# Last mixer step written out with its second norm in two parts, and the slot logits of six batches computed with the slot vectors stationary

### What does this kernel compute?

```python
tok = einsum('bnp,dp->bnd', patches, w) + b              # image patches, 16x16 at stride 8
h = concat([concat([cls, tok]) + pos, txt])              # (8, 858, 192)

x = layernorm(h)                                         # mixer, hidden size 384
a = silu(causal_conv4(x @ W1 + b1) + conv_b)
g = silu(x @ W2 + b2)
h = h + (a * g) @ Wf + bf

x = layernorm(h)                                         # soft mixture, 64 slots of one expert each
xn, phin = l2norm(x), scale * l2norm(phi)
logits = einsum('bmd,dnp->bmnp', xn, phin)
d = softmax(logits, over the tokens m)                   # dispatch
c = softmax(logits, over the slots n)                    # combine
xs = einsum('bmd,bmnp->bnpd', xn, d)
ys = gelu(xs @ w1[n] + b1[n]) @ w2[n] + b2[n]            # w1: (64, 192, 768), w2: (64, 768, 192)
h = h + einsum('bnpd,bmnp->bmd', ys, c)
```

### Which lines change?

For the batches 0 to 5 the logits are computed the other way round: PHN is stationary in two column ranges of the array, the moving operand is 512 columns of X2T (tiles 0 to 3 in one range, 3 to 6 in the other), ScalarE copies the result to SBUF (into the space of XN), and four transposes bring it back. The embedding of the next batch's second pair is cut in two so that the column maximum is turned between its parts.

The last step is written out. Its third gate product moves from GpSimd to VectorE, softmax work of batch 6 goes between the output products, the second norm of the last batch is done for tiles 0 to 3 and then for tiles 4 to 6, and the logits of tiles 0 to 3 come before the second part. `stay_busy` adds products whose result nobody reads, 24 in all.

```diff
+        HALF_TILES = (0, 3)
+        LT = XN[:, :, :].rearrange("p t n -> p (t n)")[:, 0:4 * P]
...
+        EARLY, LATE = slice(0, 4), slice(4, TILES)
...
-                    for c in range(CT):
+                    for c in range(CT if b + 1 < B else CT - 1):
                         gate(b, c)
...
+                def logits_turned(s):
+
+                    pe.wait_ge(x2t_ready, s * 4 + 4)
+                    wait(pe, xs_ready, s)
+                    for k, rows in ((0, HALF + 1), (1, HALF)):
+                        for h, t0 in enumerate(HALF_TILES):
+                            mm = nc.tensor.matmul(bank(S_BANK)[h * EXP:(h + 1) * EXP, :], PHN[0:rows, k, :], X2T[0:rows, k, t0:t0 + 4, :].rearrange("k t p -> k (t p)"),
+                                                  start=(k == 0), stop=(k == 1), tile_position=(0, h * EXP))
+                    mm.then_inc(turned_done, 1)
+
+                def logits_back(s):
+
+                    pe.wait_ge(lt_kept, s + 1)
+                    for i in range(4):
+                        mm = nc.tensor.transpose(bank(L_BANK)[:, 0:TILES * EXP].rearrange("p (t n) -> p t n", n=EXP)[:, i:i + 4:3, :], LT[:, i * P:(i + 1) * P], ident[:, :])
+                    mm.then_inc(logits_done, 1)
...
-                    if before:
+                    if before and after:
+                        logits_turned(s)
+                    if before and not after:
                         logits(s)
+                        column_turn(s)
                     if after:
                         embed(b + 1, 0)
-                    if before:
+                    if before and after:
+                        logits_back(s)
+                    if after:
+                        embed(b + 1, 1, (0,))
+                    if before and after:
                         column_turn(s)
                     if after:
-                        embed(b + 1, 1)
+                        embed(b + 1, 1, (1,))
                     if before:
                         column_wide(s)
...
+                def stay_busy(n):
+
+                    for _ in range(n):
+                        nc.tensor.matmul(bank(O_BANK[3])[:, 0:P], ident[:, :], ident[:, :], start=True, stop=True)
+
                 last = B - 1
-                inputs(last - 1)
+                s = last - 1
...
+                logits(s)
+                column_turn(s)
+                mixer_out(last, 0)
+                column_wide(s)
+                mixer_out(last, 1)
+                inputs(s)
+                mixer_out(last, 2)
+                inputs_turn(s)
+                mixer_out(last, 3)
                 turn2(last, 0)
+                turn2(last, 1)
+                pe.wait_ge(xt_kept, last)
+                logits(last, 0, range(0, 2))
+                logits(last, 1, range(2, 4))
                 pe.wait_ge(mo_used, B * 4)
-                turn2(last, 1)
-                inputs_turn(last - 1)
+                stay_busy(4)
                 turn2(last, 2)
-                pe.wait_ge(xt_kept, last)
-                logits(last, 0, (0, 1))
                 turn2(last, 3)
-                for q in range(1, 4):
-                    logits(last, q, range(2 * q, min(2 * q + 2, TILES)))
+                logits(last, 2, range(4, 6))
+                logits(last, 3, range(6, TILES))
+                stay_busy(3)
                 column_turn(last)
+                stay_busy(3)
                 column_wide(last)
+                stay_busy(7)
                 inputs(last)
+                stay_busy(2)
                 inputs_turn(last)
+                stay_busy(5)
...
+                def keep_turned(s):
+                    act.wait_ge(turned_done, s + 1)
+                    nc.scalar.activation(LT, bank(S_BANK), ACT.Identity).then_inc(lt_kept, 1)
...
+                def last_gate(b, c):
+                    dve.wait_ge(c_silu, b * CT + c + 1)
+                    dve.wait_ge(g_silu, b * CT + c + 1)
+                    img = AG[:, c, 0:RUN * ROWS].rearrange("k (t p) -> k t p", t=RUN)
+                    nc.vector.tensor_tensor(img, img, tiles_of(CV[:, c, :]), ALU.mult).then_inc(ag_ready, 1)
...
                 last = B - 1
+                s = last - 1
...
+                column_max(s)
+                last_gate(last, 2)
+                column_top(s)
+                row_shift(s)
+                column_shift(s)
+                keep_out(last, 0)
+                count2(last, 0, 1)
+                column_sum(s)
+                keep_out(last, 1)
+                count2(last, 2, 3)
+                scale2(last, EARLY, len2a)
+                column_rec(s)
+                norm2_(last, EARLY, root2a, len2a)
+                keep_xt(s)
+                keep_out(last, 2)
+                keep_out(last, 3)
                 count2(last, 4, 5)
                 count2(last, 6)
-                scale2(last)
-                norm2_(last)
-                column_rec(last - 1)
-                keep_xt(last - 1)
+                scale2(last, LATE)
+                norm2_(last, LATE)
+                combine_scale(s)
                 column_max(last)
```

More of the change, by code:

```diff
@@ L231, in build @@
         logits_done, col_max, col_turned, col_top, col_diag, col_wide, col_kept = (sem(n) for n in ("logits_done", "col_max", "col_turned", "col_top", "col_diag", "col_wide", "col_kept"))
+        turned_done, lt_kept = sem("turned_done"), sem("lt_kept")
+        len2a, root2a = sem("len2a"), sem("root2a")
         row_max, cs_ready, ce_exp, row_sum, ce_ready = (sem(n) for n in ("row_max", "cs_ready", "ce_exp", "row_sum", "ce_ready"))
@@ L471, in _, with embed @@
             def _(pe):
-                def embed(b, q):
+                def embed(b, q, ks=(0, 1)):
                     if q < 2:
@@ L477, in embed @@
                         wait(pe, g_silu, b * CT)
-                    for k in range(2):
+                    for k in ks:
                         t = 2 * q + k
@@ L486, in embed @@
                                                       start=(c + r == 0), stop=(c + r == CH))
-                    mm.then_inc(emb_done, 1)
+                    if ks[-1] == 1:
+                        mm.then_inc(emb_done, 1)
                 def turn1(b, q):
@@ L633, in _ @@
                 pe.wait_ge(wr_ready, 1)
-                for b in range(B):
-                    before, after = b > 0, b + 1 < B
+                for b in range(B - 1):
+                    before, after = b > 0, True
                     s = b - 1
@@ L677, in _ @@
                         combine_turn(s // 2)
+                def stay_busy(n):
+                    for _ in range(n):
+                        nc.tensor.matmul(bank(O_BANK[3])[:, 0:P], ident[:, :], ident[:, :], start=True, stop=True)
                 last = B - 1
-                inputs(last - 1)
+                s = last - 1
+                mixer_in(last, 0, 0)
+                mixer_in(last, 0, 1)
+                mixer_in(last, 1, 0)
+                turn2(s, 0)
+                turn2(s, 1)
+                mixer_in(last, 1, 1)
+                turn2(s, 2)
+                turn2(s, 3)
+                mixer_in(last, 2, 0)
+                mixer_in(last, 2, 1)
+                logits(s)
[7 more added lines that the diff above has]
+                mixer_out(last, 3)
                 turn2(last, 0)
+                turn2(last, 1)
+                pe.wait_ge(xt_kept, last)
+                logits(last, 0, range(0, 2))
+                logits(last, 1, range(2, 4))
                 pe.wait_ge(mo_used, B * 4)
-                turn2(last, 1)
-                inputs_turn(last - 1)
+                stay_busy(4)
                 turn2(last, 2)
-                pe.wait_ge(xt_kept, last)
-                logits(last, 0, (0, 1))
                 turn2(last, 3)
-                for q in range(1, 4):
-                    logits(last, q, range(2 * q, min(2 * q + 2, TILES)))
+                logits(last, 2, range(4, 6))
+                logits(last, 3, range(6, TILES))
+                stay_busy(3)
                 column_turn(last)
+                stay_busy(3)
                 column_wide(last)
+                stay_busy(7)
                 inputs(last)
+                stay_busy(2)
                 inputs_turn(last)
+                stay_busy(5)
                 def first(g):
@@ L789, in root1_, with root2_ @@
                     nc.scalar.activation(rs1[:, tiles], mv1[:, tiles, 1], ACT.Sqrt, bias=eps).then_inc(done, 1)
-                def root2_(s):
-                    act.wait_ge(len2, s * 3 + 2)
-                    nc.scalar.activation(sq2[:, :], sq2[:, :], ACT.Sqrt).then_inc(root2, 1)
+                def root2_(s, tiles=slice(0, TILES), measured=len2, done=root2):
+                    act.wait_ge(measured, (s * 3 if measured is len2 else 0) + 2)
+                    nc.scalar.activation(sq2[:, tiles], sq2[:, tiles], ACT.Sqrt).then_inc(done, 1)
                 def norm1_(b, tiles=range(TILES)):
@@ L906, in _ @@
                     gate_silu(b, 2)
```

(80 more changed lines are left out.)

### What did one profiled run look like?

One profiled execution on the slowest core, in us unless ns is written; L12 is line 12 of the kernel. 1 busy time (PEld: TensorE's weight loads), 2 busy tenths in 40 slices (PEclk: granted clock), 3 DMA queues, 4 the chain that ended last, 5 costly groups with the idle time before them and its releaser, 6 DMA issues.

```text
span 556.4 us, 7818 instructions
## 1 busy us (share of the span) xinstructions
PE 467.4 (84%) x3028; PEld 367.6 (66%) x3028; DVE 287.7 (52%) x755; ACT 212.3 (38%) x350; POOL 163.7 (29%) x185
## 2 busy tenths in 40 slices
PE   5779999999999999999999988788666755658961
PEld 5669879989999989999999977743221212212461
DVE  0785595795785795785776887241010101101254
ACT  2455463674684584683673663121000000000000
POOL 5355513522532532343250250032213032030300
PEclk9979999999999999999999988569888979777987
DMA  6880200200200200200000576219999999999447
GB/s 203 287 358 2 84 1 0 85 2 1 83 2 2 83 1 1 84 1 1 2 0 2 220 300 246 85 31 410 408 403 406 418 400 420 401 400 406 185 128 255
DMA packets 23056, 94.70 MB, mean 170 GB/s; under 512 B 4143, under 2 KB 7984, under 8 KB 18026
## 3 DMA queue, kind: packets, MB, share of 16 engines
q1 hardware_dynamic: 19186, 90.43, 42.0%
q10 hardware_dynamic: 1784, 3.36, 1.8%
q0 software_dynamic: 2048, 0.41, 0.4%
HBM read 88.51 MB, written 5.27 MB: 169 GB/s over the span
## 4 chain that ended last, share of the span: by engine, by line
PE 53%; DMA 20%; DVE 13%; ACT 4%; issue 4%; SPq 3%; ACTq 0%; POOL 0%; DVEq 0%
DMA STAGE<-in_ew 17%; PE PS L485 15%; PE PS L522 9%; PE PS L535 9%; PE PS L707 4%; PE PS L565 3%; PE PS L564 2%; DVE CV L1020 2%; DMA XN<-in_cls 2%; PE PS L583 2%; DVE XN L1054 2%; PE PS L762 2%; PE PS L733 2%; SPq L268 1%; PE PS L596 1%
## 5 line engine op out<-in xcount | busy, mean ns | idle before, releaser
L485 PE MATMUL PS<-Wt,XD 128*122 128x192 f32 x528 | 89.6, 328 | 0.0
L485 PEld LDWEIGHTS PS<-Wt,XD 128*122 128x122 f32 x528 | 85.2, 185 | 0.7
L1020 DVE SCALAR_TENSOR_TENSOR CV<-PS,CHAN,CV 128x857 f32<-128x857 f32 (+2 forms) x72 | 79.8, 1108 | 7.2 <-ACT CV L819 5.2
L433 POOL TENSOR_TENSOR AG<-AG,CV 128x732 f32<-128x732 f32 x24 | 51.0, 2125 | 104.9 <-ACT CV L830 104.9
L707 PE MATMUL PS<-STAGE,XPD 128*32 128x384 f32 x384 | 58.4, 636 | 27.8 <-DMA STAGE<-in_ew 26.7
L1229 DVE COPY HS<-PS 128x384 f32<-128x384 f32 x8 | 4.5, 558 | 120.1 <-PE PS L707 120.1
L294 POOL DMA_DIRECT2D YB<-YS x56 | 30.1, 545 | 116.7 <-ACT YS L950 116.5
L733 PE MATMUL PS<-STAGE,HG 128*32 128x384 f32 x384 | 48.9, 529 | 15.1 <-DMA STAGE<-in_ew 14.0
L535 PE MATMUL PS<-Wf,AG 128*122 128x192 f32 (+1 forms) x336 | 60.8, 335 | 0.0
L707 PEld LDWEIGHTS PS<-STAGE,XPD 128*32 128x32 f32 x384 | 16.6, 138 | 65.4 <-DMA STAGE<-in_ew 38.3
L535 PEld LDWEIGHTS PS<-Wf,AG 128*122 128x122 f32 (+1 forms) x336 | 56.2, 192 | 0.1
(11 more groups left out here) (135 smaller groups left out, 824.5 us busy)
## 6 DMA issues: line engine op xcount, KB each, us to landing
STAGE<-in_ew SPq DMA_DIRECT2D x63, 1152.0 KB, 21.3
X<-in_xp SPq DMA_DIRECT2D x7, 1134.0 KB, 5.2
out<-H SPq DMA_DIRECT2D x4, 504.0 KB
out<-H ACTq DMA_DIRECT2D x4, 504.0 KB
STAGE<-in_ew SPq DMA_DIRECT2D x2, 576.0 KB, 18.2
YB<-YS POOLq DMA_DIRECT2D x56, 6.0 KB, 5.2
X<-in_xp SPq DMA_DIRECT2D x1, 753.5 KB, 6.9
H<-in_txt SPq DMA_DIRECT2D x1, 672.0 KB, 6.9
```

The source lines that it names most:

```text
L433: nc.gpsimd.tensor_tensor(img, img, tiles_of(CV[:, c, :]), ALU.mult).then_inc(ag_ready, 1)
L485: mm = nc.tensor.matmul(bank(E_BANK[q])[0:ROWS, k * D:(k + 1) * D], XD[:, c, j, a:a + ROWS], Wt[:, c, r, :], start=(c + r == 0), stop=(c + ...
L1020: nc.vector.scalar_tensor_tensor(out=cv[:, d:SEQ], in0=wide(U_BANK[c])[:, 0:SEQ - d], scalar=CHAN[:, c, k:k + 1], in1=cv[:, d:SEQ], op0=AL ...
```

### How fast was the old version?

| what | value |
| --- | --- |
| median of three runs | 556.97 us |
| the profiled execution: its own time, its span | 558.24 us, 556.4 us |
| TensorE busy, share of the span | 467.4 us, 84% |
| VectorE, ScalarE, GpSimd busy | 52%, 38%, 29% |
| step of a middle batch, 194 to 239 us | 45.00 us, TensorE busy 44.80, VectorE 34.58, ScalarE 29.42; granted clock 1.00 |
| 326 to 364 us, last step's end and the last batch | 38.00 us, TensorE busy 29.58; granted clock 0.69; DMA share 0.50 |
| 364 to 400 us, first experts | TensorE busy 30.85 of 36.00 us; granted clock 0.85; DMA share 0.74 |
| 400 to 500 us, experts | 408 GB/s, DMA share 1.02 |
| GpSimd, the gate product of 732 columns (L433) | 2125 ns each, 24 of them |
| VectorE, a product or difference of 448 columns (L1078) | 0.62 us |
| ScalarE, keeping two turned tiles (L838) | 1.07 us for two of them, one after the other |
| data rate of slices 26 to 28 of 40 (348 to 389 us) | 85, 31, 410 GB/s |

### What was predicted before the run?

Bound by TensorE in the steps, then by the serial chain to the first expert group's end. Savings of 4 + 6.5 + 3 = 13.5 us gave 543.5 us, range 538 to 551.

### Did it help?

New time over old: 0.9743, so faster.

The changed kernel takes 543.37 us (median of four runs, 541.23 to 544.52) against 556.94 us (median of four): a ratio of 0.9743, 95% interval 0.9719 to 0.9767. That is 13.6 us less. The profiled execution has a span of 541.8 us, against 556.4.

What follows compares the result with a forecast made beforehand.

Steps and rivals of the forecast that it cites:

- the turned logits: Logits in each of six steps: 3.07 us becomes about 2.1 plus 0.44 for four transposes, saving 0.5 to 0.9, some 4 us.
- overlap in the last batch: Last batch: output products, slot inputs, norm, turning and four tiles' logits overlap; last logits end 6.5 us sooner after input products.
- the clock behind it: Last logits to first expert group's end: fillers keep the clock up, saving 4 to 5 us, of which 3 counted.
- the middle term: Last batch: the 6.5 us for overlap, last logits ending about 23 us after the input products instead of 29.7.
- The strongest way to a slower kernel: Steps and last batch: ranges don't overlap (5.5 us lost), clock stays low, fillers cost 4 us: 561 us; slower had chance 0.03.
- the gate product: Last step: VectorE takes about 1 us instead of 2.1, so output products begin 5 us behind input products, not 6.5.

### Why was the prediction right, and which step of it was wrong?

The kernel took 543.37 us where 543.5 was forecast, 13.6 us less than before. The forecast added up 4 us for the turned logits, 6.5 us for overlap in the last batch and 3 us for the clock behind it, and the total was right. What it said of the middle term was wrong, and that the errors of its terms cancel is luck.

**The main cause is TensorE's clock in the last step and the last batch.** In the kernel before the granted clock is 0.67 on average between the end of the last input products and the end of the first expert group, a stretch of 46.9 us, and 0.91 in the same stretch of 37.4 us after. With nothing changed but 38 products with unused results in TensorE's gaps, in the old order, the clock was 1.00, the stretch took 36.1 us, and the kernel 547.1 us instead of 558.4 on the same chip (ratio 0.981). Of these 10.8 us, 6.1 lie ahead of the end of the last logits, 2.4 between them and the first group, and 2.25 in the group. Filled gaps alone, in the old order, can thus take more off this stretch (10.8 us) than the whole change did (9.45 us). What is gained in the stretch mostly reaches the end, because the weight stream stands nearly still until the first group frees its slots: from there to the end it is 183.4 us before and 183.1 after. In the ten traces that rest is 180.6 to 183.4 us, so a gain can shrink or grow by up to 2.8 us behind the stretch.

**Turned logits, forecast 0.5 to 0.9 us in each of six steps, about 4 us: right in size, though its rows gave less.** The step is bound by TensorE, which is busy for 44.8 of 45.0 us before and after (a window of 45 us is a little longer than a step, 40.3 us). The forecast took the rate at which the slot inputs run in two column ranges (seven products of 192 columns in 1.51 us) and got 2.1 us for four products of 512 columns. The same rate gives 2.3, which with 0.44 us for the way back leaves only 0.3 us a step, 2 us in all. Eight records of 512 columns took 1.87 us; at the embedding's 4.11 us for 24 records of 192 columns they would take 3.65 one after another, so the two column ranges run side by side, and nearly in half the time. Four transposes add 0.44 us. Together that is 2.31 us instead of 3.07. From one batch's logits to the next it is 0.65 us less, and the changed kernel with only these logits put back took 546.87 us, 3.5 us more. The Trainium skill, in TensorEngine Tiling (Array Packing), section When to Use Tiling, names this very exchange of stationary and streaming operand, with two column ranges, where the streaming dimension is at most 64; by that rule, the trace agrees (1.87 us against 3.65). The strongest way to a slower kernel that the forecast named, that the ranges would not overlap, did not come about.

**The last batch's overlap, forecast 6.5 us: the step that failed.** The prediction said that output products, slot inputs, norm, turning and four tiles' logits "now overlap, so that the last logits end about 23 us after the input products instead of 29.7". They ended 25.0 us after them, 4.75 us gained, and overlap was not needed for it: the old order with its gaps filled ended them after 23.6 us, and the new order with its gaps filled after 22.5. The row of the old logits (0.44 us for two records) already was one at the lower clock, against 0.22 at the higher one; the prediction counted the clock only behind them. With both orders at 1.00, the new one ended the first group only 1.2 us sooner (by an estimate some 2 us, if the 0.95 us of fillers in its chain are left out). What the new order mainly does, as far as these runs show, is close gaps in which the clock falls: alone, without fillers and with the old logits, it made the kernel 6.9 us faster (550.21 against 557.15), and its last logits ran at 0.22 us for two records. With the second norm of the last batch in one part again, TensorE waited 3.15 us, the rows behind ran at half the clock, and the changed kernel took 551.6 us. How much the overlap brings at the full clock without any filler stays open.

**The rest, forecast 3 us of a possible 4 to 5 for the clock behind the last logits: too small.** It was 4.7 us: 2.45 us in the chain from the last logits to the first group and 2.25 us in that group. Part of the middle term was lost to the clock as well: it fell behind the logits of batch 6 after the change too, so that the first twelve records of the output products took 4.2 us instead of 2.2. VectorE needed 1.46 us for the gate product, not the 1 us assumed. The middle term was 1.75 us too large and this one 1.7 us too small, which made the total look better than its parts. Besides, the changed kernel's trace was already 1 us ahead when the first turned logits began, where nothing had been changed.

**The terms do not add up, because they buy the same thing.** Against 556 to 557 us of the old kernel on the same chips, all with the old logits: 24 fillers alone, in the old order, gained 9.4 and 9.0 us in two tests; the new order alone 6.9; both 9.3. Whoever tests the fillers by taking them out of the changed kernel finds 2.4 us and the new order seems to carry the gain; whoever adds them to the old kernel finds four times that.

What stays open: 24 fillers in the old order gave executions of 545 to 556 us, and only the lower clock of the longer ones was seen in a trace; why one execution keeps the clock and the next doesn't was not shown. The changed kernel with and without its fillers is the same program up to the first of them, and there too the first twelve records of the output products took 4.20 us in one trace and 3.77 in the other. The Trainium skill, in TensorE: Matmul & The Clock Gate, section What's actually happening, says that the full clock is granted for recent activity, and that the same kernel can differ from run to run in when it comes, since the observation is not tied to the program. No run here could show that mechanism; these differences fit it.

### What carries over to other kernels?

Before a serial stretch is reordered for overlap, look at the granted clock of each of its windows: where rows of TensorE take twice their usual time, fill the gaps ahead of them with products nobody reads, and measure again; that may give most of the gain. Judge parts of a change that feed the same resource by adding each alone to the old kernel and by taking each from the new one, since the two answers can differ fourfold, as 9.4 and 2.4 us did here. A product of 64 moving columns that reloads 128 stationary ones each time is worth turning round when two column ranges can run at once and the way back is a few transposes.

### What did the runs show of the hardware?

The clock fell here in a stretch whose gaps were short. In the kernel before, TensorE worked for 0.91 us of the 3.43 us ahead of the last step's output products, with no single idle time over 1.84 us:

```profile
329.92 0.30 PE L571 MATMUL PS<-ident,MX 128*64 128x128 f32 x1 [0.72 <-DVE MX L1058]
332.06 0.69 PE L576 MATMUL PS<-DM,ones 64*128 64x64 f32 x2 [1.84 <-DVE DM L1071]
```

The granted clock was 1.00 from 329 to 330 us, 0.62 to 331 and 0.50 to 332. It stayed at 0.50 from 333 to 337 us although TensorE was busy all the time (us, busy time of the engines, granted clock, DMA share, GB/s):

```profile
333.00:337.00 4.00, 4.00 (x14) 4.00 (x14) 2.92 (x7) 2.06 (x3) 0.00 (x0) 0.50 1.03 421
```

It was back at 1.00 from 338 us on. Twelve filler products in this gap kept it at 1.00 throughout. The Trainium skill's page TensorE: Matmul & The Clock Gate, section What's actually happening, calls the lower clock the default, released by activity; by that rule, the trace agrees.

The fallen clock was paid for after the gap: the 42 records of the output products took 9.23 us instead of 7.03, 2.2 us for a gap of 3.4.

VectorE took 1.46 us for a product of 732 columns in SBUF of which one operand is strided, 2.0 ns a column. It took 0.62 us for products of 448 columns without such a stride, 1.4 ns a column. GpSimd took 2.12 us for the same product of 732 columns.
